# Attention projection: queries and keys of a head packed in one row block, split parts of all groups kept, one store a group

## The diff under test

- The query and key of a head share its 32 rows (16 and 16), so that one item of 128 rows holds both; values are projected without padding, 192 columns instead of 384. There are 24 items instead of 36, and 14 of them stand ahead of the first step: the 12 of sample 0 and two of sample 1. The other ten go into steps 0 to 9.
- 12 items are split into parts instead of 24. The parts of all six groups have a place of their own, in memory that the exponentials (`pbuf`, `rec`) use later; ScalarE waits for the stores before the first exponential.
- Each group is stored by one DMA (128 rows of 4,608 contiguous bytes) instead of four. Its loads, as many and as large as before, are issued right behind the store for the first three groups; the stores of groups 3 to 5 come after them.
- The ones beside the values, which the padded weights produced, are written by one ScalarE instruction before the projection.
- One load of weights for each row block replaces three.

```diff
@@ -52,6 +52,8 @@
 STEPS = 24 * B * AG
+ITEMS = B * (AG * 2 + TB)
+EARLY = 14
 LEAD = 30
@@ -79,6 +81,12 @@
     return (2, 0, 1) if k == 0 else (0, 1, 2)
+
+
+def qkv_item(item):
+
+    b, n = item // 12, item % 12
+    return (b, 6 * b + n, None) if n < 6 else (b, None, b * TB + n - 6)
@@ -258,8 +266,8 @@
-        wq0 = view(arena2, 0, [3, 384])
-        wq1 = view(arena2, 1152, [3, 384], rows=DT + 1)
+        wq0 = view(arena2, 0, [2 * AG * P - D])
+        wq1 = view(arena2, 1152, [2 * AG * P - D], rows=DT + 1)
         va = view(arena2, 2304, [T, 384])
@@ -268,7 +276,7 @@
         rest = view(arena, 9216, [3, HALF])
-        parts = arena[:, 10368:12672].bitcast(BF16).rearrange("p (r j n) -> p r j n", r=4, j=3)
+        parts = arena2[:, 11520:18432].bitcast(BF16).rearrange("p (g j n) -> p g j n", g=B * AG, j=3)
         wproj = view(arena, 12672, [AG, D])
@@ -280,7 +288,7 @@
         slot = score_slots()
-        split_rows = nc.dram_tensor("split_rows", [B * AG, 2, 3, P, S], BF16, kind="Internal").ap()
+        split_rows = nc.dram_tensor("split_rows", [B * AG, P, 3, S], BF16, kind="Internal").ap()
@@ -451,29 +459,24 @@
             sp.wait_ge(y_ps, NS)
-            for k in range(3):
-                load(wq0[:, k], a["w_qkv"][k, 0:P], ld_qkv)
-                load(wq1[:, k], a["w_qkv"][k, P:D + 1], ld_qkv)
+            load(wq0, a["w_qkv"][0:P], ld_qkv)
+            load(wq1, a["w_qkv"][P:D + 1], ld_qkv)
             load(wproj, a["w_proj"].rearrange("(g p) n -> p g n", p=P), ld_qkv)
...
             def store_split(G):
-                for n in range(4 * G, 4 * G + 4):
-                    sp.wait_ge(part3, n + 1)
-                    half, w = n // 2 % 2, n % 2
-                    sp.dma_start(split_rows[G, w].rearrange("j p n -> p j n")[:, :, half * HALF:(half + 1) * HALF],
-                                 parts[:, n % 4]).then_inc(split_out[n % 4], 16)
+                sp.wait_ge(part3, 2 * G + 2)
+                sp.dma_start(split_rows[G], parts[:, G]).then_inc(split_out[G % 4], 16)
...
             def load_stacks(G):
-                for k in range(4):
-                    sp.wait_ge(split_out[k], 16 * (G + 1))
+                sp.wait_ge(split_out[G % 4], 16 * (G // 4 + 1))
                 if G >= 3:
...
                         load(stack[AD * k:AD * (k + 1), G % 3],
-                             split_rows[G, w, pair[w]].rearrange("(s r) n -> r s n", s=4)[0:AD], ld_stack[G % 3])
+                             split_rows[G, :, pair[w]].rearrange("(s w r) n -> w r s n", s=4, w=2)[w], ld_stack[G % 3])
@@ -481,10 +484,13 @@
-            for G in range(B * AG):
+            for G in range(3):
                 store_split(G)
-                if 1 <= G < 4:
-                    load_stacks(G - 1)
+                load_stacks(G)
+            store_split(3)
+            sp.wait_ge(split_out[0], 16)
+            store_split(4)
+            store_split(5)
             load_maxima(0)
@@ -597,10 +603,11 @@
                 if k == 2:
-                    for n in range(4 * B * AG):
+                    for n in range(2 * B * AG):
...
                         pool.wait_ge(part2, n + 1)
-                        g.tensor_tensor(parts[:, n % 4, 2], rest[:, n % 3], parts[:, n % 4, 1],
+                        w = slice(n % 2 * HALF, (n % 2 + 1) * HALF)
+                        g.tensor_tensor(parts[:, n // 2, 2, w], rest[:, n % 3], parts[:, n // 2, 1, w],
                                         ALU.subtract).then_inc(part3, 1)
@@ -1004,22 +1011,23 @@
             v.memset(negd0[0:1, 0:1], 0.0).then_inc(masks, 1)
-            dve.wait_ge(ld_qkv, 9 * 16)
+            dve.wait_ge(ld_qkv, 5 * 16)
...
-                b, n = item // 18, item % 18
-                if n < 12:
-                    n += 12 * b
+                b, n, t = qkv_item(item)
+                if t is None:
                     dve.wait_ge(part1, n + 1)
...
                         dve.wait_ge(part3, n - 2)
+                    w = slice(n % 2 * HALF, (n % 2 + 1) * HALF)
                     v.scalar_tensor_tensor(out=rest[:, n % 3], in0=ps[:, item % 5, 0:HALF],
-                                           scalar=(1.0 if n % 2 else qscale[:, n // 4 % AG:n // 4 % AG + 1]),
-                                           in1=parts[:, n % 4, 0], op0=ALU.mult, op1=ALU.subtract).then_inc(qkv_sb, 1)
+                                           scalar=qscale[:, n // 2 % AG:n // 2 % AG + 1],
+                                           in1=parts[:, n // 2, 0, w], op0=ALU.mult, op1=ALU.subtract).then_inc(qkv_sb, 1)
                 else:
                     dve.wait_ge(qkv_ps, item + 1)
-                    v.tensor_copy(va[:, b * TB + n - 12], ps[:, item % 5, 0:384]).then_inc(qkv_sb, 1)
+                    v.tensor_copy(va[:, t].rearrange("p (h e) -> p h e", e=32)[:, :, 0:AD],
+                                  ps[:, item % 5, 0:D].rearrange("p (h e) -> p h e", e=AD)).then_inc(qkv_sb, 1)
@@ -1053,15 +1061,15 @@
-            for item in range(18):
+            for item in range(EARLY):
                 projected(item)
...
                     row_max(r, 1)
-                    if r < 18:
-                        projected(18 + r)
+                    if EARLY + r < ITEMS:
+                        projected(EARLY + r)
                     if r % 24 == 23:
@@ -1241,13 +1249,17 @@
             shared_hidden(2)
+            sc_.activation(va.rearrange("p t (h e) -> p (t h) e", e=32)[:, :, AD:32],
+                           ones[:, 0:1].unsqueeze(2).to_broadcast([P, T * AH, AD]), ACT.Copy).then_inc(ones_k, 1)
...
             transposed(2)
-            act.wait_ge(ld_qkv, 9 * 16)
+            act.wait_ge(ld_qkv, 5 * 16)
...
             def second_part(n):
-                act.wait_ge(qkv_sb, n + 1 + TB * (n // 12))
-                sc_.copy(parts[:, n % 4, 1], rest[:, n % 3]).then_inc(part2, 1)
+                b, i = n // 6, n % 6
+                act.wait_ge(qkv_sb, 12 * b + i + 1)
+                w = slice(n % 2 * HALF, (n % 2 + 1) * HALF)
+                sc_.copy(parts[:, n // 2, 1, w], rest[:, n % 3]).then_inc(part2, 1)
@@ -1256,16 +1268,18 @@
-            for n in range(4 * B * AG):
-                item = n + TB * (n // 12)
+            for n in range(2 * B * AG):
+                item = 12 * (n // 6) + n % 6
                 act.wait_ge(qkv_ps, item + 1)
-                if n >= 4:
-                    act.wait_ge(split_out[n % 4], 16 * (n // 4))
-                sc_.activation(parts[:, n % 4, 0], ps[:, item % 5, 0:HALF], ACT.Copy,
-                               scale=(1.0 if n % 2 else qscale[:, n // 4 % AG:n // 4 % AG + 1])).then_inc(part1, 1)
+                w = slice(n % 2 * HALF, (n % 2 + 1) * HALF)
+                sc_.activation(parts[:, n // 2, 0, w], ps[:, item % 5, 0:HALF], ACT.Copy,
+                               scale=qscale[:, n // 2 % AG:n // 2 % AG + 1]).then_inc(part1, 1)
                 if n >= 1:
                     second_part(n - 1)
-            second_part(4 * B * AG - 1)
+            second_part(2 * B * AG - 1)
+            for G in range(2, B * AG):
+                act.wait_ge(split_out[G % 4], 16 * (G // 4 + 1))
+
             def values_out(G):
@@ -1563,26 +1577,25 @@
             transposed(2)
-            pe.wait_ge(ld_qkv, 9 * 16)
+            pe.wait_ge(ld_qkv, 5 * 16)
             pe.wait_ge(masks, 3)
-            pe.wait_ge(ones_k, 1)
+            pe.wait_ge(ones_k, 2)
...
             def project(item):
-                b, n = item // 18, item % 18
+                b, n, t = qkv_item(item)
                 if item >= 5:
                     pe.wait_ge(qkv_sb, item - 4)
-                if n < 12:
-                    g, half, k = n // 4, n // 2 % 2, n % 2
+                if t is None:
+                    g, half = n // 2 % AG, n % 2
                     w = slice(b * S + half * HALF, b * S + (half + 1) * HALF)
                     o = ps[:, item % 5, 0:HALF]
-                    mm(o, wq0[:, k, g * P:(g + 1) * P], xT0[:, w], start=True, stop=False)
-                    mm(o, wq1[:, k, g * P:(g + 1) * P], xT1[:, w], start=False, stop=True).then_inc(qkv_ps, 1)
+                    mm(o, wq0[:, g * P:(g + 1) * P], xT0[:, w], start=True, stop=False)
+                    mm(o, wq1[:, g * P:(g + 1) * P], xT1[:, w], start=False, stop=True).then_inc(qkv_ps, 1)
                 else:
-                    t = b * TB + n - 12
                     w = slice(t * P, (t + 1) * P)
-                    o = ps[:, item % 5, 0:384]
-                    mm(o, xT0[:, w], wq0[:, 2], start=True, stop=False)
-                    mm(o, xT1[:, w], wq1[:, 2], start=False, stop=True).then_inc(qkv_ps, 1)
+                    o = ps[:, item % 5, 0:D]
+                    mm(o, xT0[:, w], wq0[:, AG * P:], start=True, stop=False)
+                    mm(o, xT1[:, w], wq1[:, AG * P:], start=False, stop=True).then_inc(qkv_ps, 1)
@@ -1659,19 +1672,19 @@
-            for item in range(18):
+            for item in range(EARLY):
                 project(item)
```

(16 more changed lines are left out.)

## What the kernel has to compute

```python
qkv = (x @ w_qkv + b_qkv).reshape(b, n, 3, h, d)     # b=2, n=768, h=12 heads, d=16
q, k, v = qkv[:, :, 0], qkv[:, :, 1], qkv[:, :, 2]
attn = jnp.einsum('bihd,bjhd->bhij', q, k) * scale[None, :, None, None]
mask = jnp.zeros((n, n), dtype=bool).at[1:, 1:].set(jnp.eye(n - 1, dtype=bool))
attn = jax.nn.softmax(jnp.where(mask[None, None], -jnp.inf, attn), axis=-1)
out = jnp.einsum('bhij,bjhd->bihd', attn, v).reshape(b, n, c)
return out @ w_proj + b_proj
```

## Baseline

| | |
|---|---|
| median of three runs | 1072.5 us |
| the profiled execution | 1074.91 us, its span 1073.2 us |
| busy: PE / PEld / DVE / ACT / POOL | 904.4 / 640.9 / 494.6 / 304.6 / 250.6 us |
| stores of split parts (`split_rows<-arena`) | 24 of 288 KB in the page's unit |
| loads of stacks (`arena<-split_rows`) | 72 of 96 KB |
| score matmuls L1590 | 576, busy 139.4 us |
| row maxima L1034 | 288, busy 140.6 us |
| chain that ended last | PE 61%, DVE 13%, POOL 10%, issue 5%, DMA 5% |

### One profiled run, no edit

The page is one execution under the profiler, slowest core; times in us unless marked ns, Lnnn a source line. Parts: engine busy times, 40 slices in busy tenths (PEclk is TensorE's granted clock), DMA queues, the critical chain, the costliest instruction groups (busy, mean ns, idle before and its releaser), DMA issues.

```text
span 1073.2 us, 15156 instructions
## 1 busy us (share of the span) xinstructions
PE 904.4 (84%) x5538; PEld 640.9 (60%) x5539; DVE 494.6 (46%) x1205; ACT 304.6 (28%) x702; POOL 250.6 (23%) x246
## 2 busy tenths in 40 slices
PE   2675898896899999988778999998889909999993
PEld 1153665655677777755433555655552608999993
DVE  5978267311111111364448877874059971222221
ACT  0000344120222222314121666666622101211210
POOL 7771001025000000173230000000112112454432
PEclk9955598598999999998866999999999868999997
DMA  8500930002011111232860023300124012676751
GB/s 194 156 3 0 286 112 1 0 26 74 26 37 33 33 37 34 63 86 85 148 149 20 6 42 47 46 3 2 34 84 174 1 55 70 187 223 181 229 154 14
DMA packets 76421, 84.67 MB, mean 79 GB/s; under 512 B 12089, under 2 KB 67634, under 8 KB 76360
## 3 DMA queue, kind: packets, MB, share of 16 engines
q1 hardware_dynamic: 66760, 71.15, 24.3%
q0 software_dynamic: 9600, 12.69, 5.1%
HBM read 63.06 MB, written 20.64 MB: 78 GB/s over the span
## 4 chain that ended last, share of the span: by engine, by line
PE 61%; DVE 13%; POOL 10%; issue 5%; DMA 5%; ACT 3%; SPq 1%; ACTq 0%; DVEq 0%; POOLq 0%
PE ps L1590 8%; PE ps L1765 6%; PE ps L1505 6%; PE ps L1782 5%; PE ps L1639 5%; PE ps L1486 4%; PE ps L1487 4%; PE ps L1772 3%; POOL arena L559 3%; POOL arena L553 2%; DVE tidx L1089 2%; DVE tval L1088 2%; POOL sorted_x L584 2%; DVE arena L1091 2%; PE ps L1496 2%
## 5 line engine op out<-in xcount | busy, mean ns | idle before, releaser
L1590 PE MATMUL ps<-arena 99*128 99x384 bf16 (+1 forms) x576 | 139.4, 343 | 21.5 <-DVE mxh L1034 11.9
L1034 DVE TENSOR_REDUCE mxh<-ps 128x1 f32<-128x384 f32 x288 | 140.6, 550 | 36.6 <-PE ps L1590 22.0
L1279 ACT ACTIVATE arena<-ps 128x384 f32<-128x384 f32 x288 | 119.9, 498 | 84.9 <-PE ps L1593 53.8
L1590 PEld LDWEIGHTS ps<-arena 99*128 99x128 bf16 (+1 forms) x576 | 53.3, 101 | 85.2 <-DVE mxh L1034 23.8
L967 DVE COPY arena<-ps 128x768 f32<-128x768 f32 x31 | 29.7, 958 | 160.4 <-PE ps L1496 160.4
L593 POOL DMA_INDIRECT arena<-sorted_y,slots x24 | 23.1, 961 | 196.7 <-DMA sorted_y<-arena 189.8
L652 POOL DMA_INDIRECT out<-arena,slot_id x32 | 46.1, 1441 | 97.9 <-DVE arena L1126 90.5
L1765 PE MATMUL ps<-arena 128*128 128x192 f32 x384 | 67.6, 334 | 1.3 <-ACT arena L1304 1.3
L1117 DVE TENSOR_TENSOR arena<-arena,ps 128x384 f32<-128x384 f32 x48 | 26.6, 554 | 87.4 <-ACT arena L1310 84.4
L1505 PE MATMUL ps<-arena 128*128 x372 | 65.7, 326 | 1.1 <-DVE arena L967 1.1
L1765 PEld LDWEIGHTS ps<-arena 128*128 128x128 f32 x384 | 65.1, 196 | 1.7 <-ACT arena L1304 1.7
(11 more groups left out here) (307 smaller groups left out, 1554.5 us busy)
## 6 DMA issues: line engine op xcount, KB each, us to landing
arena<-in_expert_head SPq DMA_DIRECT2D x16, 768.0 KB, 4.5
arena<-in_expert_down SPq DMA_DIRECT2D x16, 576.0 KB, 7.1
split_rows<-arena SPq DMA_DIRECT2D x24, 288.0 KB, 2.6
arena<-split_rows SPq DMA_DIRECT2D x72, 96.0 KB, 4.2
arena<-in_expert_tail SPq DMA_DIRECT2D x16, 384.0 KB, 5.1
arena<-in_down SPq DMA_DIRECT2D x9, 576.0 KB
arena<-in_up SPq DMA_DIRECT2D x9, 384.0 KB
sorted_x<-zero SPq DMA_DIRECT2D x1, 2976.0 KB, 15.4
```

The source lines that it names most:

```text
L1034: v.tensor_reduce(mxh[:, r % 24, half:half + 1], ps[:, 5 + k % 3, 0:HALF], AX.X, ALU.max).then_inc(row_free[k % 3], 1)
L1279: sc_.activation(pbuf[:, u % NPB, half * HALF:(half + 1) * HALF], ps[:, 2 + (2 * u + half) % 3, 0:HALF], ACT.Exp).then_inc(p_sb, 1)
L1590: last = mm(o, x[0:rows, G % 3, s, i * P:(i + 1) * P], y[0:rows, G % 3, s, half * HALF:(half + 1) * HALF], start=True, stop=not diag)
```

## A guess before measuring

The prediction took a chain of handovers from 491 to 585 us, not one engine, as the limit. Scores 7 us earlier plus 25 us saved in the interleaved stage gave 32 us: 1041 us, between 1033 and 1051.

## Measured

Change in run time: -2.6%.

The kernel after took 1043.6 us (median of four runs, 1040.5 to 1044.6), the kernel before 1071.3 us. The ratio is 0.9739, with a 95% interval of 0.9697 to 0.9782: 28 us faster, between 23 and 32. The profiled execution after took 1043.57 us, its span was 1041.8 us, 31.4 us less than before.

What follows compares the result with a forecast made beforehand.

Steps and rivals of the forecast that it cites:

- chain of handovers: From 491 to 585 us, ahead of the attention's steady part, handovers set the time, not one engine.
- The stall of VectorE for want of buffers: Row pass with interleaved projections: VectorE stands still up to 6.8 us, as ScalarE lacks free buffers until stores behind loads land.
- The first score 7 us earlier: Group 0 complete at 499.6, then 4 us store, 5.6 issuing loads, 4 until the last lands: scores start at 513.
- The interleaved stage 39 instead of 64 us: From first score to column scores: 10 us, 8 us and 21 us of steps, 39 instead of 64, saving 25.
- The first term: The four interleaved steps with queries and keys should take 10 us, as the first ones did before (520.8 to 531.0).
- the second: The six interleaved steps with values should take about 1.4 us each, 8 in all.
- The plain steps: Twenty steps without projections take 21 us: 13 for twelve and 0.94 each for eight more.
- What follows is unchanged and moves up whole.: Everything behind the start of column scores stays the same and comes 7 + 25 = 32 us earlier.
- The rival way: Three store-and-load round trips of 25 us each delay column scores by 5 us: 1078 us; slower by over 1% 0.01.

## Afterwards

### Why the prediction was right, and where it was a little off

**The main cause.** The attention's first stage was a chain of handovers between ScalarE, the DMA queue and TensorE, as the prediction had it. From the first projection to the first step with column scores it took 94.4 us before and 61.6 us after, 32.8 us less, and the span fell by 31.4 us. Two parts of the change carry this, and they nearly add up. With twelve buffers of parts in the old kernel and nothing else, the stage took 75.4 us, 19.0 less, and the kernel 1057.2 us (ratio 0.984 to the kernel before). With the whole change but only as much memory for parts as before (two groups), it took 81.5 us, 12.9 less, and the kernel 1062.8 us (ratio 0.989). So about three fifths of the gain is that ScalarE no longer waits for a free buffer while stores stand behind loads. The rest came with the packing: half as many items of queries and keys are projected and split, and each group leaves in one store. These two were not tried apart. The new place of the loads is worth about 1 us of it, and the narrow values nothing that can be seen.

**The stall of VectorE for want of buffers.** The prediction said that VectorE stood still for up to 6.8 us because ScalarE had no free buffer until stores that queue behind loads had landed. That is shown both ways. Twelve buffers in the old kernel took the stalls away: its steps with queries and keys ran at 1.7 us each. Buffers of two groups in the new one brought back stalls of 8.8 and 8.5 us and made its stage 19.9 us longer. What the prediction doesn't name is a second price of the stalls: the granted clock was 0.50 behind each, and the two steps there took 3.4 and 3.2 us instead of 1.7, some 6 us in all beside the 11.3 us of the two stalls themselves.

**The first score 7 us earlier.** It came 8.1 us earlier, 0.5 of it because the stage itself began earlier in that profile. The sum was 4 us for the store of group 0, 5.6 for issuing its loads and 4 until the last lands. The store was mis-sized: 2.8 us from its issue to the issue of the loads behind it, where nothing else was moving. In the old kernel a first store of half the size (288 KB, in rows of 768 bytes instead of 4,608) freed its buffer 2.4 us after its issue, so the larger store cost little more. The Trainium skill, "DMA: Bandwidth & Descriptors", section "Anatomy of one DMA — SWDGE (gpsimd) path", has a fixed 2.0 us and then 436 GB/s for a DMA issued by GpSimd; an estimate from that page is 3.35 us for 576 KB. The trace shows less for SyncE's, 2.8 us, and agrees that the size is the smaller part of a store that moves alone. The two stores behind it, each issued right behind twelve loads, took 5.8 us in the same way. From the issue of the loads to the first score 10.2 us passed, 9.6 by the prediction. Most of what brought the score forward is that two items and one store make a group: with the next group's store put ahead of the loads again, the first score fell back by only 1.6 us and the kernel took 1043.0 us, no more than after the change. Twelve buffers in the old kernel brought it forward by 1.2 us only.

**The interleaved stage 39 instead of 64 us.** From the first score to the step with column scores it was 65.8 us and became 40.6, 25.2 less where 25 were forecast. The four steps with queries and keys took 11.7 us (10 forecast), the six with values 6.2 us (8 forecast), the twenty plain ones 22.0 us (21 forecast). The first term was too small and the second too large, and they cancel; that the saving came out to within 0.2 us is in part luck. The four steps ran long at half clock: the granted clock was 0.50, the lower level of 1.2 GHz, for the first 4 us behind a pause of 4.6 us. The plain steps were under-read: the prediction took 13 us for the last twelve of the kernel before, which took 14.6 (571.3 to 585.9). Their last six take 8.8 us in both kernels instead of 5.6, since VectorE prepares the maxima of a group between them and at the end waits 1.5 us for TensorE. The shortfall stands on both sides and hardly touches the saving.

**"What follows is unchanged and moves up whole."** This is the step that was slightly off in the sum. The stage ended 33.3 us earlier, but from there to the first search for the largest eight (the expert selection) 220.5 us passed instead of 218.8, so 1.7 us were lost again. No cause in the change is shown for it: in the four variants the same stretch took 218.6 to 220.9 us, those with padded values and with few buffers at either end, which is the spread of single profiles. The medians give 28 us (23 to 32), the profiled pair 31; the 32 us of the forecast lie at the edge of the interval.

**The rival way.** Round trips of store and loads of 25 us each would have made the kernel slower. They took at most 11.3 us (the stores of the first three groups were issued at 499.1, 507.4 and 518.7), so the last stores were issued by 533, where the prediction had them land near 545, and the first exponential, which needs their memory, was at 552.

**What was in the change and brought nothing.** Narrow values save 2.3 us in the loop (8.5 to 6.2 us for six steps). With values padded again the kernel took 1042.5 us, the same as after the change (1043.6) within the spread of runs. With narrow values TensorE has no work for 4.6 us ahead of the first score and starts it at the lower clock; with padded ones it works up to 0.6 us before, and the first four steps took 8.5 us instead of 11.7.

### What to carry to other kernels

When an engine waits for a free buffer, look in the queue's own timeline for what stands ahead of the store that frees it: here stores were stuck behind loads in program order, and buffers for all groups, in memory that was needed only later, gave 19 us where no engine was the limit. Look also at the granted clock behind a stall: here the slow steps behind two stalls cost 6 us beside the 11 us of the stalls. When two causes are plausible, run each half of the change alone: two runs showed that both count and nearly add up. Work taken from an engine that then only waits was worth nothing here, and on TensorE it cost the clock of what came next.

### What the runs showed of the hardware

- The clock of TensorE gave back what narrow values had saved. After 4.6 us without a matmul a pair of 384-column f32 matmuls took 1.49 us in the profile instead of 0.81, and the granted clock was 0.50 for 4 us, then 0.66 over the next 4, then 1.00. The Trainium skill, "TensorE: Matmul & The Clock Gate", section "Part 1: The HAM clock gate (the "warmup" mystery)", says that the array runs at 1.2 GHz by default and at 2.4 GHz after sustained work; the trace agrees, with 0.50 behind the pause of 4.6 us and 1.00 where the pause was 0.6 us.
- Beside plain steps, where TensorE is paced by VectorE's reductions, the granted clock was low as well (0.50 from 540 to 552 us after the change). In the part of it that can be compared it cost nothing: from 530.6 to 543.7 us VectorE made 28 reductions in 13.09 us without a gap, while the clock went from 1.00 (531 to 535 us) to 0.60 and 0.50 (539 to 543 us).
- A stall of a few us was followed by slow matmuls: in the kernel before, TensorE paused for 6.3 and 3.9 us in the stalls of the loop, and the granted clock was 0.50 for 4 us behind each.
- A store of 576 KB that moved alone took 2.8 us until the loads behind it were issued, and 5.8 us behind twelve loads; one of 288 KB freed its buffer after 2.4 us. A store beside twelve loads made their way from issue to use 1.5 us longer (11.7 against 10.2 us); the next group's loads were issued in that time too.
